# Drains between GpSimd's pieces, an interleaved first tile, and weight preparation moved to ScalarE

**Profile.** How to read it: one execution, slowest core, us unless ns; L and a number is a source line. 1 busy time by engine, 2 the same in 40 slices (tenths; PEclk the granted TensorE clock), 3 DMA queues, 4 the chain that set the end, 5 groups by cost and what they waited for, 6 DMA issues and landing times.

```text
span 1146.6 us, 22049 instructions; the slowest of 8 cores (1138.6 to 1146.6 us)
## 1 busy us (share of the span) xinstructions
PE 1078.6 (94%) x8499; PEld 698.8 (61%) x8572; DVE 662.0 (58%) x1082; ACT 322.4 (28%) x568; POOL 191.1 (17%) x334
## 2 busy tenths in 40 slices
PE   4778989999999999999899999999999999999997
PEld 3335555668668667757757847847858744444443
DVE  6866656635555555465464474474431467666667
ACT  4721313122432442442441441441441420000000
POOL 0698888810000000000000000000000000000000
PEclk9988989999999999999999999999999999999999
DMA  8614333312212312212222122041036323444442
GB/s 265 169 58 127 111 128 112 129 38 74 57 37 75 57 38 75 38 56 75 33 52 69 25 75 65 23 81 47 2 74 195 101 65 101 129 131 127 144 131 92
DMA packets 89334, 99.79 MB, mean 87 GB/s; under 512 B 66192, under 2 KB 66192, under 8 KB 89232
## 3 DMA queue, kind: packets, MB, share of 16 engines
q1 hardware_dynamic: 67824, 78.46, 24.5%
q0 software_dynamic: 4224, 14.68, 4.0%
q10 hardware_dynamic: 17184, 5.25, 2.4%
HBM read 53.81 MB, written 29.36 MB: 73 GB/s over the span
## 4 chain that ended last, share of the span: by engine, by line
PE 84%; DVE 6%; DMA 3%; issue 2%; DVEq 2%; ACT 2%; POOL 1%; ACTq 0%; SPq 0%; POOLq 0%
PE PS L372 18%; PE PS L419 17%; PE PS L435 15%; PE PS L554 14%; PE PS L345 6%; PE PS L575 4%; DMA UTH<-BC 2%; PE PS L403 2%; PE PS L484 1%; PE PS L503 1%; PE PS L524 1%; PE PS L535 1%; PE PS L448 1%; DVE BC L858 1%; PE PS L511 1%
## 5 line engine op out<-in xcount | busy, mean ns | idle before, releaser
L372 PE MATMUL PS<-WV,UTH 128*128 128x512 bf16 x682 | 162.3, 387 | 16.7 <-DMA UTH<-BC 10.4
L554 PE MATMUL PS<-WV,WQ 128*128 128x512 bf16 x752 | 167.1, 379 | 1.1 <-issue 0.3
L554 PEld LDWEIGHTS PS<-WV,WQ 128*128 128x128 bf16 x768 | 74.9, 98 | 90.7 <-issue 0.7
L435 PE MATMUL PS<-UTH,WG 128*128 128x256 bf16 x1024 | 129.2, 273 | 0.0
L372 PEld LDWEIGHTS PS<-WV,UTH 128*128 128x128 bf16 x704 | 67.0, 99 | 99.6 <-issue 28.6
L1406 POOL TENSOR_SCALAR HBD<-HS,PAR 128x256 f32<-128x256 f32 x32 | 17.9, 572 | 652.8 <-PE PS L511 534.4
L435 PEld LDWEIGHTS PS<-UTH,WG 128*128 128x128 bf16 x1024 | 97.5, 98 | 18.7 <-issue 5.9
L419 PE MATMUL PS<-UTH,WK 128*128 128x256 bf16 x704 | 88.5, 274 | 0.0
L372 PE MATMUL PS<-WV,UTL 128*128 128x512 bf16 x339 | 84.7, 387 | 0.7
L345 PE MATMUL PS<-WF,UQT 128*128 128x512 bf16 x305 | 72.0, 388 | 9.8 <-ACT VS L1106 5.2
L419 PEld LDWEIGHTS PS<-UTH,WK 128*128 128x128 bf16 x704 | 69.4, 99 | 12.3 <-issue 0.6
(11 more groups left out here) (199 smaller groups left out, 1624.7 us busy)
## 6 DMA issues: line engine op xcount, KB each, us to landing
XS<-x SPq DMA_DIRECT2D x20, 512.0 KB, 4.3
x2s<-XS SPq DMA_DIRECT2D x16, 512.0 KB, 3.3
os<-OFS SPq DMA_DIRECT2D x16, 512.0 KB, 2.9
WQ<-os SPq DMA_DIRECT2D x16, 512.0 KB, 6.0
WK<-x2s SPq DMA_DIRECT2D x16, 512.0 KB, 4.8
y<-WK SPq DMA_DIRECT2D x15, 512.0 KB, 2.6
WG<-wf SPq DMA_DIRECT2D x8, 512.0 KB, 14.6
WQ<-wv SPq DMA_DIRECT2D x4, 512.0 KB, 18.6
```

Source lines behind the costliest of these rows:

```text
L372: ins = e.matmul(ps, x[:, dt * 256 + il * 128:dt * 256 + (il + 1) * 128], WV[:, c:c + 512], start=(n == 0), stop=(n == 23))
L435: ins = e.matmul(ps[:, m * 256:(m + 1) * 256], WG[:, c:c + 128], x[:, dt * 256:(dt + 1) * 256], start=(n == 0), stop=(n == 23))
L554: ins = e.matmul(ps, OT[t % 4][:, b:b + 128], WV[:, c:c + 512], start=(n == 0), stop=(n == 23))
```

**Timings so far.**

| what | before |
| --- | --- |
| time, median of 3 runs (lowest to highest) | 1143.99 us (1143.67 to 1144.4) |
| the profiled execution's own time; its slowest core's span | 1148.13 us; 1146.6 us |
| spans of the 8 cores in it | 1138.6 to 1146.6 us |
| busy share of the span: PE, PEld, DVE, ACT, POOL | 94%, 61%, 58%, 28%, 17% |
| PE busy in 0-40, 40-60, 60-80, 80-100, 100-120 us | 20.5, 15.2, 17.9, 15.1, 15.6 us |
| PE busy in 120-140, 140-180, 180-220, 220-260 us | 19.7, 35.6, 37.6, 39.6 us |
| granted TensorE clock in 40-60, 60-80, 80-100, 100-120 us | 1.00, 0.83, 0.91, 0.91 |
| the subtraction of the mean on VectorE (L761), first tile of round 1; second tile | 6.32 us; 0.75 us |

**Computes.**

```python
def block(x, Wq, Wk, Wv, Wgk1, Wgk2, bgk2, Wg, gnw, Wo, rhs):      # x: 1 x 16384 x 1024, f32
    x = x + 0.5 * ffn(layernorm(x), rhs)
    x = x + attn(layernorm(x), Wq, Wk, Wv, Wgk1, Wgk2, bgk2, Wg, gnw, Wo)
    return x + 0.5 * ffn(layernorm(x), rhs)

def ffn(lhs, rhs):                                                  # int8 matmul, 1024 x 1024
    ls, rs = absmax(lhs, axis=-1) / 127, absmax(rhs, axis=0) / 127
    return (clip(round(lhs / ls)) @ clip(round(rhs / rs))) * ls * rs

def attn(x, ...):                                                   # gated linear attention, 16 heads
    q, k, v, g = x @ Wq, x @ Wk, x @ Wv, x @ Wg                     # 512, 512, 1024, 1024 columns
    gk = log_sigmoid(x @ Wgk1 @ Wgk2 + bgk2) / 16
    # per head: h = h * exp(gk_t) + k_t v_t ; o_t = (q_t / sqrt(32)) h
    o = rmsnorm(scan(q, k, v, gk)) * gnw * (g * sigmoid(g))
    return o @ Wo
```

**Patch.** It has three parts. GpSimd puts a `drain()` between its 256-column pieces. For the first tile of round 0, TensorE computes both halves of v together (high x high, low x high, then, after the transposes of the second tile, high x low), where before it finished one half first; VectorE's order around it changes with it. And ScalarE makes the high parts of Wq, Wg and Wo and scales Wo (`act_hi`), at fixed places in its short rounds: 4 chunks in round 0, 10 in round 1 and 10 in round 2. GpSimd keeps the loads, the low parts and Wo's stores.

```diff
@@ -183,9 +183,9 @@
     signal("a_wfm", [(c,) for c in A_ROUND])
     signal("a_wfr", [(c,) for c in A_ROUND])
     signal("v_wfr", [(c,) for c in range(8) if c not in A_ROUND])
-    signal("g_hi", [(w, c) for w in ("wq", "wg", "wo") for c in range(8)])
+    signal("a_hi", [(w, c) for w in ("wq", "wg", "wo") for c in range(8)])
     signal("g_lo", [(w, c) for w in ("wq", "wg", "wo") for c in range(8)])
-    signal("g_sc", chunks8)
+    signal("a_sc", chunks8)
     d_x, d_x2 = [sem("d_x0"), sem("d_x1")], [sem("d_x20"), sem("d_x21")]
     d_wf = [sem(f"d_wf{c}") for c in range(8)]
     d_wk = [sem(f"d_wk{c}") for c in range(2)]
@@ -366,8 +366,6 @@
             if x is UTL and h == 0:
                 e.wait_ge(*(at("v_ul", r, il) if r <= NP else (d_utl[il], 16 * (r - NP))))
             for dt in range(8):
-                if (r, il, h) == (0, 0, 0) and n < 16:
-                    e.wait_ge(*at("g_wvl" if lo else "a_wvh", dt))
                 c = lo * 8 * D + dt * D + h * 512
                 ins = e.matmul(ps, x[:, dt * 256 + il * 128:dt * 256 + (il + 1) * 128], WV[:, c:c + 512],
                                start=(n == 0), stop=(n == 23))
@@ -376,6 +374,25 @@
                     if k == n:
                         other()
         done(ins, "t_v", r, il, h)
+
+    def pe_v_first(e):
+
+        ps = [unit(e, "v", 0, 0, h) for h in range(2)]
+        e.wait_ge(*at("a_uh", 0, 0))
+        for k, (x, lo) in enumerate(((UTH, 0), (UTL, 0), (UTH, 1))):
+            if k == 1:
+                e.wait_ge(*at("v_ul", 0, 0))
+            for h in range(2):
+                for dt in range(8):
+                    if h == 0 and k != 1:
+                        e.wait_ge(*at("g_wvl" if lo else "a_wvh", dt))
+                    c = lo * 8 * D + dt * D + h * 512
+                    ins = e.matmul(ps[h], x[:, dt * 256:dt * 256 + 128], WV[:, c:c + 512],
+                                   start=(k + dt == 0), stop=(k == 2 and dt == 7))
+                if k == 2:
+                    done(ins, "t_v", 0, 0, h)
+            if k == 1:
+                pe_u(e, 0, 1)
 
     def pe_z(e, r):
         if r > NP:
@@ -581,10 +598,8 @@
         pe_busy(e, 24)
         pe_u(e, 0, 0)
         for r in range(NP):
-            pe_v(e, r, 0, 0)
             if r == 0:
-                pe_u(e, 0, 1)
-                pe_v(e, r, 0, 1)
+                pe_v_first(e)
                 pe_z(e, r)
                 pe_v(e, r, 1, 0)
                 pe_gk(e, r)
@@ -594,6 +609,7 @@
                 pe_qk(e, "k", WK, r, 0)
                 pe_f1(e, r + 1, 1)
             else:
+                pe_v(e, r, 0, 0)
                 pe_z(e, r)
                 pe_v(e, r, 0, 1)
                 pe_gk(e, r)
@@ -985,8 +1001,9 @@
         e.wait_ge(*at("a_abc"))
         dve_apply(e, 0, 0)
         dve_u(e, 0, 0)
-        dve_apply(e, 0, 1)
+        dve_f1(e, 0, 1)
         dve_ul(e, 0, 0)
+        dve_x2(e, 0, 1)
         dve_u(e, 0, 1)
         dve_ul(e, 0, 1)
         for r in range(NP):
@@ -1244,15 +1261,45 @@
         for c in range(3, 8):
             act_wvh(e, c)
 
+    later = [(w, c) for w in ("wq", "wg", "wo") for c in range(8)]
+
+    def split(i):
+
+        w, c = later[i]
+        n = KD if w == "wq" else D
+        if w == "wo":
+            return STG[i % 4][:, 0:n], OFS[:, 0:D], OFS[:, D:2 * D]
+        dst = WQ if w == "wq" else WG
+        return STG[i % 4][:, 0:n], dst[:, c * n:(c + 1) * n], dst[:, (8 + c) * n:(9 + c) * n]
+
+    def act_hi(e, i):
+        w, c = later[i]
+        s, hi, _ = split(i)
+        e.wait_ge(d_gst[i % 4], 16 * (i // 4 + 1))
+        if i == 0:
+            e.wait_ge(*at("g_wvl", 7))
+        if w == "wo":
+            done(e.activation(s, s, AF.Identity, scale=GNP[:, 0:1]), "a_sc", c)
+            if c > 0:
+                e.wait_ge(d_gwo, 32 * c)
+            e.wait_ge(*at("a_sc", c))
+        done(e.copy(hi, s), "a_hi", w, c)
+
     def scalar_body(e):
+        todo = iter(range(len(later)))
+
+        def his(n):
+            for _ in range(n):
+                act_hi(e, next(todo))
+
         act_setup(e)
         act_istd2(e, 0, 0)
         act_uh(e, 0, 0)
         act_istd2(e, 0, 1)
         for r in range(NP):
-            act_v(e, r, 0, 0)
             if r == 0:
                 act_uh(e, 0, 1)
+                act_v(e, r, 0, 0)
                 act_v(e, r, 0, 1)
                 act_z(e, r)
                 act_v(e, r, 1, 0)
@@ -1261,17 +1308,22 @@
                 act_uq(e, r + 1, 0)
                 act_v(e, r, 1, 1)
             else:
+                act_v(e, r, 0, 0)
                 act_z(e, r)
+                his(1)
                 act_istd(e, r + 1)
                 act_v(e, r, 0, 1)
                 act_log(e, r)
                 act_uq(e, r + 1, 0)
                 act_v(e, r, 1, 0)
             act_uq(e, r + 1, 1)
+            his(2 if r == 0 else 4)
             act_decay(e, r)
             act_istd2(e, r + 1, 0)
+            his(2 if r == 0 else 1)
             if r > 0:
                 act_v(e, r, 1, 1)
+                his(4)
             act_istd2(e, r + 1, 1)
             act_uh(e, r + 1, 0)
             for il in range(2):
@@ -1324,9 +1376,13 @@
             act_uqb(e, t)
 
 
-    def pieces(n):
-
-        return [slice(i, i + 256) for i in range(0, n, 256)]
+    def pieces(e, n):
+
+
+        for i in range(0, n, 256):
+            if i > 0:
+                e.drain()
+            yield slice(i, i + 256)
 
     def gpsimd_body(e):
         e.iota(ST[:, 1:2].bitcast(I32), [[0, 1]], channel_multiplier=1)
@@ -1335,57 +1391,45 @@
         for c in range(8):
             e.wait_ge(*at("a_wvh", c))
             hi, lo = WV[:, c * D:(c + 1) * D], WV[:, (8 + c) * D:(9 + c) * D]
-            for p in pieces(D):
+            if c > 0:
+                e.drain()
+            for p in pieces(e, D):
                 ins = e.tensor_tensor(lo[:, p], WVS[c][:, p], hi[:, p], ALU.subtract)
             done(ins, "g_wvl", c)
         for c in range(8):
             e.wait_ge(d_wk[c // 4], 16 * 4)
-            for p in pieces(KD):
+            if c > 0:
+                e.drain()
+            for p in pieces(e, KD):
                 ins = e.tensor_copy(WK[:, c * KD:(c + 1) * KD][:, p], WKS[c][:, p])
             done(ins, "g_wkh", c)
         for c in range(8):
             e.wait_ge(*at("g_wkh", c))
             hi, lo = WK[:, c * KD:(c + 1) * KD], WK[:, (8 + c) * KD:(9 + c) * KD]
-            for p in pieces(KD):
+            if c > 0:
+                e.drain()
+            for p in pieces(e, KD):
                 ins = e.tensor_tensor(lo[:, p], WKS[c][:, p], hi[:, p], ALU.subtract)
             done(ins, "g_wk", c)
         e.wait_ge(*at("g_wk", 7))
         e.wait_ge(*at("v_wfr", 7))
         e.wait_ge(*at("a_wfr", A_ROUND[-1]))
-        todo = [(w, c) for w in ("wq", "wg", "wo") for c in range(8)]
         dram = {"wq": wq_d, "wg": wg_d, "wo": wo_d}
 
         def load(i):
-            w, c = todo[i]
-            ncol = KD if w == "wq" else D
+            w, c = later[i]
             if i >= 4:
-                e.wait_ge(*at("g_lo", *todo[i - 4]))
-            e.dma_start(STG[i % 4][:, 0:ncol], dram[w][c * 128:(c + 1) * 128, :]).then_inc(d_gst[i % 4], 16)
+                e.wait_ge(*at("g_lo", *later[i - 4]))
+            e.dma_start(split(i)[0], dram[w][c * 128:(c + 1) * 128, :]).then_inc(d_gst[i % 4], 16)
 
         for i in range(3):
             load(i)
-        for i, (w, c) in enumerate(todo):
-            if i + 3 < len(todo):
+        for i, (w, c) in enumerate(later):
+            if i + 3 < len(later):
                 load(i + 3)
-            ncol = KD if w == "wq" else D
-            s = STG[i % 4][:, 0:ncol]
-            e.wait_ge(d_gst[i % 4], 16 * (i // 4 + 1))
-            if w == "wo":
-                for p in pieces(ncol):
-                    ins = e.tensor_scalar(s[:, p], s[:, p], GNP[:, 0:1], 1.0, ALU.mult, op1=ALU.mult)
-                done(ins, "g_sc", c)
-                hi, lo = OFS[:, 0:D], OFS[:, D:2 * D]
-                e.wait_ge(*at("g_sc", c))
-                if c > 0:
-                    e.wait_ge(d_gwo, 32 * c)
-            else:
-                dst = WQ if w == "wq" else WG
-                hi, lo = dst[:, c * ncol:(c + 1) * ncol], dst[:, (8 + c) * ncol:(9 + c) * ncol]
-            for p in pieces(ncol):
-                ins = e.tensor_copy(hi[:, p], s[:, p])
-            done(ins, "g_hi", w, c)
-            e.wait_ge(*at("g_hi", w, c))
-            for p in pieces(ncol):
+            s, hi, lo = split(i)
+            e.wait_ge(*at("a_hi", w, c))
+            for p in pieces(e, D if w != "wq" else KD):
                 ins = e.tensor_tensor(lo[:, p], s[:, p], hi[:, p], ALU.subtract)
             done(ins, "g_lo", w, c)
             if w == "wo":
```

**After the run.** Slower: a run takes 4.8% more time than it did.

The changed kernel takes 1200.68 us (median) against 1143.83 us before in the same comparison: a ratio of 1.0484, 95% interval 1.0465 to 1.0504. One of the four executions behind the median of 1200.68 us (1248.23 us) ran in a slower state that the chip falls into now and then, and every ratio here is of executions outside it. The profiled execution took 1201.02 us, its slowest core's span is 1199.4 us. On TensorE the stretch from the first main round to the end is as before: 1146.6 - 221.28 = 925.3 us before, 1199.4 - 276.27 = 923.1 us after, counted from the first v matmul of round 3. The whole loss lies in the short rounds.

What follows compares the result with a forecast made beforehand. TensorE bounds the kernel, waiting for other engines in short rounds. Wo's lockstep delays statistics from 210.29 to 242-256 us; with about 6 us slack and the front's 9 us counted, net loss 26-40 us, plus clock: 1174 us, range 1160-1189.

Steps and rivals of the forecast that it cites:

- The direction: Whole kernel: slower by over 0.2%, given a chance of 0.92; faster by over 0.2% had 0.06.
- the chain: Round 2: ScalarE makes Wo's chunks between store landings, the next round's second-tile statistics stand behind them, TensorE's transposes need those.
- lockstep: Round 2, chunks 17 to 23: each cast waits for the previous chunk's low parts and stores, 54 to 68 us for seven.
- the sum: Whole kernel: net loss 26 to 40 us, the front's 9 us included, plus a little for the clock.
- 6 us of slack: Round 2: the second tile's transposes ran some 7 us after the statistics before, so about 6 us of delay are free.
- A chunk's price: Round 2, each Wo chunk: cast 1.02 us, low parts 2.55, stores landing 4 to 6; some 7.7 to 9.7 with drains.
- The front's size: All that lies ahead of the first state matmul: a gain of some 9 us.
- its two terms: Front: interleaving hides TensorE's 2.57 us wait for Wv's low parts; drains may let VectorE into its 6.32 us subtraction, worth 5.5.
- the start of the lockstep: Round 2: ScalarE's group of four begins at about 184 us, chunks 15 and 16 are done by about 188, then 17 to 23.
- A little more for a clock that falls: Whole kernel: a small unsized extra loss because the clock falls while TensorE idles.

**Why the prediction was wrong.**

**The cause of the measured outcome.** The change made the kernel 57 us slower (1200.68 against 1143.83 us), and the main cause is that ScalarE, in order, stands waiting until Wo's stores have landed. A chunk of Wo may be written to its one output tile only when both stores of the chunk before have landed. GpSimd waited for that with little else to do; on ScalarE the copies of v and the statistics that TensorE needs stand behind it, 58.0 us of waits in seven steps. Two runs show it, both set against the changed kernel without the drains in GpSimd's splitting of Wq, Wg and Wo (1179.48 us). With Wo's scaling and high parts put back on GpSimd the kernel took 1137.66 us, 41.8 less; with ScalarE's work left as it was and Wo written to two output tiles in turn, it took 1156.72 us, 22.8 less. Those 22.8 us are waiting; whether the other 19.1 are the waits that are left or the work itself, no run divides. The second cause, 21 us (1200.68 to 1179.48), was those drains: behind a load of GpSimd's own they stood until it had landed.

**The direction was right, and so was the chain.** The prediction said that ScalarE would go through Wo's chunks in lockstep with GpSimd and the stores, that the statistics of the next round's second tile stand behind the last one, and that TensorE waits for them in order. The waits of TensorE show this: 33.6 us for a copy of v and 21.3 us for the statistics, both in round 2. The copy of v, behind Wo's fourth chunk, the prediction did not name; the sum did not need it, since the statistics come another 35 us later. Of the 6 us of slack behind the statistics 4.4 were there: they came 58.9 us later than before, and the first state matmul of round 2 came 54.5 us later.

**A chunk's price came out right, in part by luck.** It was put at 7.7 to 9.7 us, from a cast, the low parts and the landing as the trace before had them, with about 0.1 us for the drains. Six of the seven intervals took 8.4 to 9.8 us, 54.7 us together. But the low parts took 3.3 to 4.6 us with the drains and not 2.55, and the stores landed at the fast end of the 4 to 6 us allowed (3.9 to 5.0 us from the low parts to the next cast).

**The front's size was right, its terms only in part.** It was to win some 9 us, though its two terms, 2.57 and 5.5 us, add up to 8.1, and it won 10.3 (the first state matmul of round 0 from 119.47 to 109.13 us). VectorE's subtraction went from 6.32 to 0.75 us, as forecast; TensorE's wait for Wv's low parts was to vanish and was halved, from 2.57 to 1.30 us. Not in the sum were two things that nearly cancel: a wait of TensorE for VectorE, which multiplies k by the decay, 3.8 us before, is gone, and Wk is late: TensorE waits 3.3 us for its low parts, which it hadn't before. With the front alone (the setup's drains and the interleaved tile, ScalarE without its share) the kernel takes 1132.61 us, 1.1% less than before.

**The step that failed** was the start of the lockstep: "chunks 15 and 16" (the last of Wg and the first of Wo) "are done by about 188" and "Chunks 17 to 23 then follow", with the drains as a small change in a chunk's price. It sized the drains by what they do between two pieces and not by what they do behind a transfer. Behind loads they stood 2.6 to 4.5 us from round 1 to Wo's first chunk, and that did two things. In round 1, ScalarE waited three times for a staging tile that GpSimd gave back late (5.86, 5.68 and 5.83 us); the round took 7.8 us longer, and the group of four chunks in round 2 began at 191.5 us and not at 184. And in round 2 GpSimd was behind when Wo began, so that the first interval took 19.84 us and not 8.7. The statistics came at 269.15 us and not at 242 to 256: about 20 us above the middle of that range. 7.5 of them are the late start, 11.1 the first interval (19.84 - 8.7), 2.5 the other six (54.7 - 6 x 8.7), less about 1 that the first two chunks took less. The late start is not the drains' alone: without them round 1 still takes 55.2 us where it took 52.7. What ScalarE's share of Wq and Wg costs there the prediction put at nothing; round 1 took 54.1 us with that share and without Wo and the later drains, and 50.8 with the front alone.

Without the later drains the kernel takes 1179.48 us, inside the range that was forecast, and the statistics come at 249.89 us, in the middle of 242 to 256. That agreement is in part luck: the group began at 189.28 us and not at 184, and the seven intervals took 57.5 us together and not 61. And the forecast of 1174 us is not quite the sum's: its middle, 33 us of loss, gives 1177 us before anything for the clock.

**A smaller term.** The 8 matmuls that follow the 33.6 us wait took 3.57 us, where 8 of the same line and shape just before the wait took 1.89 us. The granted clock was 0.50 in 234.4 to 238 us, the lower of the two levels (1.2 GHz against 2.4), and 1.00 in 190 to 200 us; over round 2 it is 0.72 in the mean. "A little more for a clock that falls" was right in sign.

**What to carry to other kernels.**

Before work is moved to an idle engine, list what it must wait for, not only how long it runs: here ScalarE, 28% busy, could not lend its idle time to a step that waits for a transfer, since all that stood behind it in its queue waited too (41.8 us with that step's own work, at least 22.8 of them waiting). Leave steps that hang on a store's landing on the engine whose queue holds nothing urgent, or give them a second output tile (23 us here). And a drain on an engine that issues its own transfers must be priced where a transfer is in flight, not between two computations.

**What the runs showed of the hardware that was not expected.**

- A drain on GpSimd, with a load in flight that GpSimd itself had issued, ended when the load had landed: the pieces behind the drain started 0.09 us after the casts on ScalarE that the load released (149.29 and 149.38 us, 156.01 and 156.10 us, 162.88 and 162.97 us). Without drains GpSimd began its pieces 0.02 us after the load's issue and ran them through in 2.55 us. Between two pieces with no load in flight GpSimd stood idle for 0.15 to 0.32 us at a drain. Whether the drain waits for the landing itself or for something that ends with it was not tried.
- GpSimd's back-to-back pieces shut VectorE out for longer than one instruction. Before, VectorE's subtraction (one f32 tile in SBUF to another) started at 71.65 us and ended at 77.97, 0.55 us after GpSimd's run of subtractions had ended at 77.42 us; on the eight cores it took 6.2 to 8.9 us. With drains between GpSimd's pieces it took 0.75 us, while GpSimd was in a run of casts; and a scaling of VectorE from SBUF to SBUF that fell into GpSimd's run of subtractions with drains (75.38 to 77.67 us) took 1.16 us. No run took the setup's drains out alone. The rows, GpSimd's before and VectorE's after:

```profile
72.37 5.05 POOL L1350 TENSOR_TENSOR WK<-GS,WK 128x256 bf16<-128x256 f32 x8
...
75.99 1.16 DVE L800 TENSOR_SCALAR SCR<-SCR,ST 128x1024 f32<-128x1024 f32 x1
```

The Trainium skill, "SBUF — State Buffer", section "SBUF: two separate sides", says that the port pair that VectorE and GpSimd share is locked for a whole instruction, for some of VectorE's instructions, and that the other engine fully blocks. The trace agrees that one blocks the other. That sentence does not say who gets the pair next; here VectorE was kept out over some nine of GpSimd's pieces of 0.63 us.
